# Two tiles of gathered rows in flight instead of four, in a recommendation head

## The diff under test

The constant that says how many tiles' rows may be on their way at once goes from 4 to 2. GpSimd's request for tile t then waits for the landing of both gathers of tile t - 2 instead of t - 4. Tiles 0 and 1 are asked for without a wait. Nothing else differs.

```diff
 SLOTS = 2
-IN_FLIGHT = 4
+IN_FLIGHT = 2
 WARM = 6
```

## The program it belongs to

```python
users = interactions[:, 0]            # 2048 pairs
items = interactions[:, 1]
all_embed = jnp.concatenate([users_emb_w[users], items_emb_w[items]], axis=1)   # 32 + 32
h = jax.nn.relu(all_embed @ w1.T + b1)           # 128
h = jax.nn.relu(h @ w2.T + b2)                   # 128
cross = jax.nn.one_hot(items, NUM_ITEMS, dtype=h.dtype)      # 1250
head_in = jnp.concatenate([cross, h], axis=1)
return jax.nn.sigmoid(head_in @ w_head.T + b_head)           # 2048 x 1250, float32
```

## The kernel as it stood

| What | Value |
|---|---|
| Time, median of 3 runs (lowest to highest) | 66.93 us (66.69 to 67.22) |
| The profiled execution's own time | 67.26 us |
| Its span | 65.4 us |
| TensorE busy | 55.4 us (85%) |
| VectorE, ScalarE busy | 43.3 us, 40.8 us |
| GpSimd's 16 item and 16 user requests, busy | 15.3 us and 15.2 us, from 2.92 us on |
| GpSimd's last user request begins | 41.95 us |
| VectorE's split of tile 1, 5 and 15 begins | 10.58, 23.01 and 51.88 us |
| DMA | 21.86 MB, mean 334 GB/s |
| Split waiting for user rows' landing (L219) | 3.5 us in 4 waits, longest 1.8 us |
| GpSimd waiting for rows | none |
| Median time from a store's issue to its landing | 8.1 us (halves of a tile), 4.4 us (the last one) |

### One profiled run, no edit

The page is one execution under the profiler, slowest core; times in us unless marked ns, Lnnn a source line. Parts: engine busy times, 40 slices in busy tenths (PEclk is TensorE's granted clock), DMA queues, the critical chain, the costliest instruction groups (busy, mean ns, idle before and its releaser), DMA issues.

```text
span 65.4 us, 915 instructions
## 1 busy us (share of the span) xinstructions
PE 55.4 (85%) x284; PEld 43.4 (66%) x284; DVE 43.3 (66%) x111; ACT 40.8 (62%) x91; POOL 31.2 (48%) x38
## 2 busy tenths in 40 slices
PE   1999949799999759999999999999999999992000
PEld 1444406578888548788878888888888878881000
DVE  3810774459496095997599888797978879966000
ACT  0621942566568727677876768787777879978000
POOL 4287688688678778768868876820000000000000
PEclk9999999999999999999999999999999999999985
DMA  0489998988989899999999999999999999999940
GB/s 0 51 303 345 321 320 248 245 324 223 367 184 363 291 380 418 411 405 418 400 413 414 412 412 409 417 416 416 412 400 385 413 413 396 384 368 371 357 134 8
DMA packets 8368, 21.86 MB, mean 334 GB/s; under 512 B 1580, under 2 KB 2476, under 8 KB 8364
## 3 DMA queue, kind: packets, MB, share of 16 engines
q0 software_dynamic: 2816, 10.77, 46.0%
q1 hardware_dynamic: 4972, 10.29, 41.5%
q10 hardware_dynamic: 576, 0.76, 3.9%
HBM read 11.56 MB, written 10.24 MB: 333 GB/s over the span
## 4 chain that ended last, share of the span: by engine, by line
PE 53%; POOL 16%; DMA 12%; issue 6%; ACT 2%; DVE 2%
PE acc L358 37%; DMA rows<-user_rows,idx 9%; POOL rows L179 9%; POOL rows L183 7%; PE ps_h L354 4%; DMA idx<-pairs 3%; PE ps_x L338 2%; PE ps_h L350 2%; PE acc L386 2%; PE acc L391 2%; PE acc L389 2%; PE acc L388 2%; PE ps_h L349 1%; ACT rows L308 1%; DVE rows L242 1%
## 5 line engine op out<-in xcount | busy, mean ns | idle before, releaser
L242 DVE TENSOR_TENSOR rows<-acc,rows 128x625 f32<-128x625 f32 (+2 forms) x35 | 25.8, 749 | 3.4 <-PE acc L358 2.4
L308 ACT ACTIVATE rows<-rows 128x625 f32<-128x625 f32 (+2 forms) x35 | 23.3, 677 | 1.5 <-DVE rows L242 1.1
L179 POOL DMA_INDIRECT rows<-item_rows,idx x16 | 15.3, 958 | 6.0 <-issue 4.6
L183 POOL DMA_INDIRECT rows<-user_rows,idx x16 | 15.2, 950 | 4.9 <-issue 4.9
L358 PE MATMUL acc<-bias_parts,bias_sel 128*128 128x512 f32 (+1 forms) x42 | 11.0, 366 | 0.0
L358 PE MATMUL acc<-w_hid_hi,h2T_lo 128*128 128x512 f32 (+1 forms) x39 | 10.6, 380 | 0.0
L358 PE MATMUL acc<-w_hid_hi,h2T_hi 128*128 128x512 f32 (+1 forms) x39 | 10.0, 366 | 0.0
L358 PE MATMUL acc<-w_hid_lo,h2T_hi 128*128 128x512 f32 (+1 forms) x39 | 9.6, 355 | 0.0
L294 ACT ACTIVATE h1T<-ps_h,b_sb 128x128 f32<-128x128 f32 x16 | 5.9, 368 | 5.9 <-PE ps_h L350 5.9
L298 ACT ACTIVATE h2T_hi<-ps_h,b_sb 128x128 fp32r<-128x128 f32 x15 | 5.5, 368 | 6.3 <-PE ps_h L354 6.3
L396 PE MATMUL ps_x<-warm_pe 128*128 128x512 f32 x12 | 7.4, 778 | 1.5 <-DVE warm_pe L190 1.5
(11 more groups left out here) (39 smaller groups left out, 54.9 us busy)
## 6 DMA issues: line engine op xcount, KB each, us to landing
probs<-rows SPq DMA_DIRECT2D x20, 312.5 KB, 8.1
probs<-rows SPq DMA_DIRECT2D x3, 625.0 KB, 6.6
probs<-rows SPq DMA_DIRECT2D x6, 256.0 KB, 3.5
w_hid_f<-w_hiddenT ACTq DMA_DIRECT2D x1, 625.0 KB, 4.5
rows<-item_rows,idx POOLq DMA_INDIRECT x16, 7.1
rows<-user_rows,idx POOLq DMA_INDIRECT x16, 8.1
probs<-rows SPq DMA_DIRECT2D x2, 113.0 KB, 4.6
probs<-rows ACTq DMA_DIRECT2D x1, 113.0 KB, 4.4
```

Of the source, the lines that this page charges most:

```text
L179: nc.gpsimd.indirect_dma_start(out=rows[:, at + UD:at + ROW], out_offset=None, in_=item_rows, in_offset=bass.IndirectOffsetOnAxis(ap=idx[: ...
L183: nc.gpsimd.indirect_dma_start(out=rows[:, at:at + UD], out_offset=None, in_=user_rows, in_offset=bass.IndirectOffsetOnAxis(ap=idx[:, 2 * ...
L242: nc.vector.tensor_tensor(logits(t, c, n), acc[t % SLOTS][:, c:c + n], logits(t, c, n), ALU.add).then_inc(s_sum, 1)
L308: nc.scalar.activation(logits(t, c, n), logits(t, c, n), ACT.Sigmoid).then_inc(s_prob, 1)
```

## Timing with the edit

The kernel takes 76.62 us (median of 10 runs, 75.08 to 77.56) against 66.92 us before (10 runs, 66.11 to 67.80). The profiled execution took 76.69 us, with a span of 74.9 us (65.4 before).

What follows compares the result with a forecast made beforehand. It took TensorE and full DMA engines (about 411 GB/s) as nearly even limits, the gathers setting the first stage. 66.93 + 2.1 (ten tiles at a longer period) - 1.0 (shorter store drain) = 68.0 us, 8 in 10 between 66.3 and 71.5 us.

Steps and rivals of the forecast that it cites:

- The direction and the mechanism: Gathers' period becomes half their latency or GpSimd's 2.5 us, whichever is longer; on the path; slower by over 1%: 0.53.
- the size of the period: Row gathers with two tiles in flight: 3.1 us, the middle of 2.5 and 3.7, against 2.89 us before.
- the upper end: Tile 5's latency of 1.25 + 6.2 = 7.45 us, which gives a gather period of 3.7 us.
- The term: Ten tiles, 5 to 15, split every 3.1 us in place of 2.89 us: 2.1 us lost on the path.
- the bracket: Gather period between 2.5 us (tile 1, 5.0 us of latency) and 3.7 us (tile 5, 7.45 us).
- Tile 5: End of the gather-set first stage, its rows landing at 23 us before the change; the sum has no term for it.
- The tail: Stores draining some 4.4 us after the last sigmoid: less behind at the end, so 1.0 us given back.
- The stated way to no loss: Stores fill every DMA gap, order of bytes doesn't matter, shorter drain: 66.3 us; no chance of its own given.

## Review

### Why the prediction was wrong

The main cause first. With two tiles in flight, a tile's rows can be asked for only once per half loop, and the loop from landing to request to landing is 7.68 us. That makes a tile every 3.84 us, where TensorE needs one every 2.84 us (so far apart were the splits of the last tiles before the change, with TensorE busy without a gap). TensorE then waits for a tile's rows nearly every time (13 waits on the split, 8.1 us in all). Three tiles in flight, with nothing else changed, took 67.07 us in place of 76.62; with two in flight and a useless fill by GpSimd (0.95 us) between each landing and the next request, with no DMA work added, the kernel took 85.45 us.

- **The direction and the mechanism** were right. The prediction said that the gathers' period becomes half of their latency, that the loss lies on the path because a tile is split only when it has landed, and that it falls on the ten tiles from 5 to 15.
- **The step that failed is the size of the period.** The prediction put it at 3.1 us, since "most of the 9.4 us is queueing and will shrink", and took the middle between a tile with little ahead of it (5.0 us of latency, period 2.5) and tile 5 (7.45 us, period 3.7), so a loop of 6.2 us. The loop was 7.68 us, and the period of the splits 3.97 us, above even the upper end. The term came to 10.83 us in place of 2.1 us.
- **Less of the latency goes with the other tiles than was assumed.** With one tile in flight the loop is still 5.55 us, more than half of the 9.35 us before the change, and not far from the 5.0 us of tile 1. One second tile in flight brings the loop to 7.68 us. From four tiles to two the median from first request to last landing fell only from 9.35 to 7.05 us, by a quarter, where the limit was halved.
- **The stores do as much to the latency as the other tiles.** With the limit left at four and only the stores of tiles 0 to 14 left out, a tile took 5.65 us from first request to last landing between 24 and 36 us, in place of 9.35 us.
- **The stores were not in the two tiles that the bracket was made of.** Tile 1 lands before the first store, and tile 5 meets only the first few: the stores took 21.6% of the DMA engines' time from 15 to 23 us before the change, but 41% from 24 to 36 us, before and after it. Without them two tiles in flight have a loop of at most 5.88 us and cost 2.3 us in place of 9.7 (65.76 against 63.50 us). So the two ends of the bracket were no equals: the steady stage looks like the upper one or worse.
- **Tile 5** was taken as unchanged and is 1.30 us later, since the limit already holds the requests from tile 2 on.
- **The tail** was given 1.0 us back, and gave 2.63 us. SyncE's wait for the last stores fell from 4.4 to 2.2 us; the rest is a shorter way from the last split to the last sigmoid. It was the right sign.
- **The stated way to no loss**, that stores would keep the engines full so that the order of the same bytes wouldn't matter, came about in one half only: the busy share did stay at 0.96 to 1.00, but the rate fell from 411 to 329 GB/s between 24 and 36 us.

The Trainium skill, on the page "DMA: Bandwidth & Descriptors", section "Anatomy of one DMA — SWDGE (gpsimd) path", gives a DMA from GpSimd a fixed part of about 2 us beside its bytes at 436 GB/s. For an item gather of 656 KB that makes an estimate of 2.0 + 1.5 = 3.5 us, of which 2.0 us don't depend on the bytes. It is more here: in the median an item gather took 4.5 us from request to landing with one tile in flight, and as long with four in flight and no stores but the last tile's. The measurement decides.

What stays open is how the 7.68 us divide between waiting behind the other tile and sharing with the stores. With one tile in flight the loop is 5.55 us, with two and no stores at most 5.88 us, so some 2 us of the 7.68 come only with both together; but with one tile in flight the stores are slower too (1.24 in place of 1.89 MB from 24 to 36 us), so the two aren't cleanly parted. Asking for the user rows ahead of the wait took the 1.25 us between the two requests out of the loop and gained nothing (76.61 us), as the item rows then landed later; why, no run shows. Which of the DMA engines' queues holds the rows up wasn't measured.

### What to carry to other kernels

A limit on requests in flight is a throughput limit: divide the loop from a landing to the next landing that it allows by the number in flight, and hold it against the time of the stage that consumes the rows. The latency for this must come from the busiest stage, with the stores running, and a lower limit should not be credited with a much shorter latency unless a run shows it. Here three tiles cost nothing, two cost 9.7 us, so a limit just above the edge looks free, and a step further isn't.

### What was unexpected of the hardware

**A busy share near 1 was no sign of full DMA engines.** From 24 to 36 us, DMA queues of the kernel before, of the kernel after, and of four tiles in flight with no stores but the last tile's (packets, MB, share of 16 engines; q0 holds the gathers, q1 the stores):

```profile
q0 software_dynamic: 788, 2.97, 61.1%
q1 hardware_dynamic: 867, 1.93, 41.3%
```

```profile
q0 software_dynamic: 531, 2.03, 56.9%
q1 hardware_dynamic: 851, 1.89, 41.0%
```

```profile
q0 software_dynamic: 832, 3.12, 89.4%
```

The share times 16 engines times 12 us, divided by the packets, is the mean time of a gather packet: 0.611 x 192 / 788 = 149 ns before, 0.569 x 192 / 531 = 206 ns after. With a third fewer packets the gathers book nearly the same share. The 206 ns come again with four tiles in flight and no stores, in a kernel that runs at TensorE's pace, so long packets alone don't make a kernel slow. It may be that time in which a packet waits is counted as busy; no run here shows that, or for what it waits.

**A fill on GpSimd held up VectorE.** With two tiles in flight and GpSimd filling a spare buffer of 128x1024 values between each landing and the next request, VectorE's cast of 128x64 elements took 910 ns in the mean, 196 ns without the fill. VectorE's timeline has one that began together with GpSimd's fill at 28.10 us, which lasted 0.95 us, and the last one, with which no fill begins (the cast of line 219 stands in line 221 of that kernel):

```profile
28.07 1.03 DVE L221 CAST emb<-rows 128x64 fp32r<-128x64 f32 x1 [1.78 <-DMA rows<-user_rows,idx]
...
72.40 0.20 DVE L221 CAST emb<-rows 128x64 fp32r<-128x64 f32 x1 [2.08 <-DMA rows<-user_rows,idx]
```

The first and its fill were set off by the same landing. The Trainium skill, on the page "SBUF — State Buffer", section "Who interferes with whom", says that casts can use a second port that VectorE shares with GpSimd, and that the later of the two then waits for the whole instruction of the other. The trace agrees in the length, with 1.03 us for the cast beside 0.95 us for the fill; which of the two came first it leaves open, as their records start 0.03 us apart. This isn't what made that kernel slower: the last cast is as short as without the fill, and its later start, 72.40 in place of 64.01 us, holds 8.39 of the 8.7 us that the span grew.
